# Attention and feed-forward layer on eight cores: stage barriers removed, denominator sums partly on TensorE, context product on GpSimd

**Profiler page.** The page is one execution under the profiler, slowest core; times in us unless marked ns, Lnnn a source line. Parts: engine busy times, 40 slices in busy tenths (PEclk is TensorE's granted clock), DMA queues, the critical chain, the costliest instruction groups (busy, mean ns, idle before and its releaser), DMA issues.

```text
span 3106.8 us, 45173 instructions; the slowest of 8 cores (3099.1 to 3106.8 us)
## 1 busy us (share of the span) xinstructions
PE 2827.6 (91%) x14208; PEld 1181.3 (38%) x14208; DVE 2274.2 (73%) x2623; ACT 1854.2 (60%) x2305; POOL 105.8 (3%) x179
## 2 busy tenths in 40 slices
PE   4999898899999999999999999999999658998884
PEld 2554343343333333333333333333333223443331
DVE  2554455288888888888888888888888834666564
ACT  4663000367767767767767667677677535666663
POOL 0001122000000000000000000000000000000000
PEclk9999999899999999999999999999999989999996
DMA  7445554201011011011011011011012924444432
GB/s 176 169 168 143 151 160 138 51 11 26 18 26 26 18 25 26 13 26 31 13 25 33 13 25 33 11 26 33 11 26 38 170 68 110 133 127 129 133 111 88
DMA packets 215773, 214.37 MB, mean 69 GB/s; under 512 B 179314, under 2 KB 187506, under 8 KB 206323
## 3 DMA queue, kind: packets, MB, share of 16 engines
q1 hardware_dynamic: 160916, 109.13, 13.4%
q0 software_dynamic: 16560, 68.71, 10.7%
q10 hardware_dynamic: 38064, 33.62, 3.4%
HBM read 169.44 MB, written 67.15 MB: 76 GB/s over the span
## 4 chain that ended last, share of the span: by engine, by line
DVE 37%; PE 22%; DVEq 15%; ACT 8%; issue 7%; DMA 6%; SPq 3%; ACTq 2%; POOLq 0%; POOL 0%
DVE acc L649 20%; DVEq L650 9%; DVE rec L666 5%; PE psP L354 5%; PE psA L381 3%; DMA kst<-kernT 3%; SPq L207 3%; PE psC L397 2%; ACT PT L982 2%; PE psC L338 2%; PE psX L338 2%; PE psP L338 2%; PE psD L338 2%; DVEq L556 1%; PE psA L376 1%
## 5 line engine op out<-in xcount | busy, mean ns | idle before, releaser
L649 DVE TENSOR_TENSOR acc<-acc,PT 128x1024 f32<-128x1024 f32 x960 | 1174.2, 1223 | 124.3 <-issue 109.8
L982 ACT ACTIVATE PT<-psA 128x1024 bf16<-128x1024 f32 x1024 | 992.9, 1021 | 444.1 <-PE psA L381 398.8
L381 PE MATMUL psA<-Qh,Kh 128*128 128x512 bf16 x2048 | 534.0, 383 | 0.0
L397 PE MATMUL psC<-PT,Vh 128*128 128x512 bf16 x2048 | 527.3, 380 | 1.0 <-ACT PT L982 1.0
L354 PE MATMUL psP<-h1fm,wK 128*128 128x512 bf16 x1984 | 484.8, 380 | 19.0 <-POOLq L197 19.0
L841 ACT ACTIVATE Kh<-psP,bqkv_sb 128x512 bf16<-128x512 f32 x124 | 85.2, 687 | 363.9 <-PE psP L354 363.9
L397 PEld LDWEIGHTS psC<-PT,Vh 128*128 128x128 bf16 x2048 | 200.7, 98 | 244.1 <-issue 3.7
L354 PEld LDWEIGHTS psP<-h1fm,wK 128*128 128x128 bf16 x1984 | 193.1, 98 | 250.5 <-issue 23.0
L376 PE MATMUL psA<-negr,onesm 1*128 1x512 bf16 x2048 | 203.1, 385 | 69.6 <-ACT PT L982 67.0
L381 PEld LDWEIGHTS psA<-Qh,Kh 128*128 128x128 bf16 x2048 | 158.9, 98 | 239.0 <-issue 118.9
L423 PE MATMUL psA<-wob,cxt 128*128 128x512 bf16 x1024 | 242.5, 401 | 0.0
(11 more groups left out here) (159 smaller groups left out, 2467.8 us busy)
## 6 DMA issues: line engine op xcount, KB each, us to landing
xst<-x SPq DMA_DIRECT2D x32, 1024.0 KB, 5.9
kst<-kernT SPq DMA_DIRECT2D x16, 1024.0 KB
Vh<-vhh SPq DMA_DIRECT2D x16, 1024.0 KB, 7.2
out<-outt ACTq DMA_DIRECT2D x16, 1024.0 KB, 4.9
wv<-wv POOLq DMA_DIRECT2D x4, 2048.0 KB, 24.5
vhh<-vst POOLq DMA_DIRECT2D x32, 256.0 KB, 2.6
wK<-wqk POOLq DMA_DIRECT2D x16, 512.0 KB, 5.1
wQ<-wqk POOLq DMA_DIRECT2D x16, 512.0 KB, 5.1
```

The costliest lines, as they stand in the source:

```text
L381: mm = te.matmul(psA[j // 2][:, (j % 2) * 512:(j % 2 + 1) * 512], Kh[h % 2][:, kc * 128:(kc + 1) * 128], Qh[:, q * 512:(q + 1) * 512], sta ...
L397: mm = te.matmul(psC[:], Vh[h % 2][:, kc * 128:(kc + 1) * 128], PT[u % 2][:, j * 512:(j + 1) * 512], start=(kc == 0), stop=(kc == 31), ski ...
L649: v.tensor_add(acc[:], acc[:], part).then_inc(c_acc, 1)
L982: s.activation(PT[u % 2][:, i * 1024:(i + 1) * 1024], psA[i][:], AF.Exp, scale=SMS).then_inc(a_e, 1)
```

**Starting point.**

| What | us |
|---|---|
| time, median of 3 runs | 3110.35 (3108.57 to 3511.85) |
| the profiled execution: its own time, its span | 3108.44, 3106.8 |
| TensorE busy (matmul) | 2827.6 (91%) |
| VectorE busy | 2274.2 (73%) |
| ScalarE busy | 1854.2 (60%) |
| GpSimd busy | 105.8 (3%) |
| VectorE adding `PT` halves into `acc`, 960 times | 1174.2, 1223 ns each |
| VectorE reciprocal, 64 times | 214.9, 3357 ns each |
| one query block, from the reciprocal at 1241.94 to the next at 1271.61 | 29.67 |
| stages as the trace shows them: values / heads 0 to 14 / head 15 / feed-forward | about 0 to 545 / 556 to 2392 / 2392 to 2513 / 2520 to the end |

**Task.**

```python
def reference(x, Wqkv_w, Wqkv_b, out_w, out_b, kernel, bias):   # x (4, 4096, 2048) f32
    x = x + layernorm(attention(layernorm(x)))    # 16 heads of 128
    x = x + layernorm(ffn(layernorm(x)))
    return x

def attention(h):
    q, k, v = split(h @ Wqkv_w.T + Wqkv_b)
    scores = einsum('bthd,bshd->bhts', q, k) / sqrt(128)
    return einsum('bhts,bshd->bthd', softmax(scores), v) @ out_w.T + out_b

def ffn(x):      # fake_quant: 8 bits, round(x / scale) * scale, scale = max|x| / 127
    y = fake_quant(x, rows) @ fake_quant(kernel, columns) + fake_quant(bias)
    return fake_quant(relu(y), rows)
```

**Patch.** The barriers go; each engine waits instead for the things that it uses. The identity is made by GpSimd in place of DMAs, and the value weights are issued after the first input tile has landed. VectorE adds a unit's 2048 columns in one instruction into a wider `acc` (the wait of the exponential is now for the whole unit), except for the third unit of each block: TensorE sums that one into `psD`, each 512-column quarter with a 32-column stationary of ones into its own group of 32 output partitions, and VectorE adds `psD`/32 while folding. The product context x reciprocal moves to GpSimd, the context stores from SyncE's queue to ScalarE's, the squares for the norms have one buffer in place of two, and the large loads for stage 3 are issued from other places.

```diff
+    TILED = 2
+    def acc_count(u):
+        return 7 * (u // 8) + u % 8 + (1 if u % 8 < TILED else 0)
...
-    def phase_end(eng, k):
-        eng.drain().then_inc(ph, 1)
-        eng.wait_ge(ph, 5 * k)
...
-        for k in range(64):
-            h, q = k // 4, k % 4
-            if q == 0 and 1 <= h < 15:
-                sp.wait_ge(m_d, 32 * h)
-                value_load(sp, h + 1)
-            if k == 60:
-                sp.wait_ge(m_p, group_of(15, 11))
-                kernel_load(sp, 0, DC)
-            sp.wait_ge(c_ctx, k + 1)
-            sp.dma_start(ctxh[h][:, q * 512:(q + 1) * 512], ctxst[k % 2][:]).then_inc(s_ctx[k % 2], 16)
-        sp.wait_ge(s_ctx[0], 512)
-        sp.wait_ge(s_ctx[1], 512)
-        phase_end(sp, 2)
+        for h in range(1, 15):
+            sp.wait_ge(m_d, 32 * h)
+            value_load(sp, h + 1)
+        sp.wait_ge(s_kqs, 256)
+        sp.wait_ge(s_bq, 16)
+        sp.wait_ge(m_p, group_of(15, 11))
+        kernel_load(sp, 0, DC)
...
+    def context_pool(gp, k):
+        gp.wait_ge(c_rec, k + 1)
+        gp.wait_ge(a_cx, k + 1)
+        if k >= 2:
+            gp.wait_ge(s_ctx[k % 2], 16 * (k // 2))
+        gp.tensor_mul(ctxst[k % 2][:], ctxu[:], rec[:]).then_inc(c_ctx, 1)
...
+        gp.wait_ge(c_init, 1)
+        gp.affine_select(idn[:], onesm[:], pattern=[[-1, 128]], compare_op=OP.is_equal, fill=0.0, base=0,
+                         channel_multiplier=1).then_inc(c_id, 1)
+        gp.wait_ge(d_x[0], 16)
         value_weights(wv0, 0)
         value_weights(wv1, 1)
...
+        for k in range(63):
+            context_pool(gp, k)
...
+            if k == 59:
+                gp.wait_ge(m_p, group_of(15, 11))
+                for fg in range(4):
+                    gp.dma_start(wob[:, fg * 8192:(fg + 1) * 8192], wo_d[:, fg * 8192:(fg + 1) * 8192]
+                                 ).then_inc(d_wo, 16)
...
+        if v != TILED:
+            mm.then_inc(m_d, 1)
+    def denominators_pe(te, u):
+        if u >= 8:
+            te.wait_ge(c_den, u // 8)
+        for j in range(4):
+            mm = te.matmul(psD[32 * j:32 * j + 32, :], ones_32[:], PT[u % 2][:, j * 512:(j + 1) * 512],
+                           start=True, stop=True, skip_group_check=True)
         mm.then_inc(m_d, 1)
...
             if u >= 1:
                 context_pe(te, u - 1)
+            if v == TILED + 1:
+                denominators_pe(te, u - 1)
...
     def accumulate_dve(v, u):
-        for i in range(2):
-            v.wait_ge(a_e, 2 * u + i + 1)
-            part = PT[u % 2][:, i * 1024:(i + 1) * 1024]
-            if u % 8 == 0 and i == 0:
-                v.tensor_copy(acc[:], part).then_inc(c_acc, 1)
-            else:
-                v.tensor_add(acc[:], acc[:], part).then_inc(c_acc, 1)
-            v.drain()
+        v.wait_ge(a_e, 2 * u + 2)
+        if u % 8 == 0:
+            v.tensor_copy(acc[:], PT[u % 2][:]).then_inc(c_acc, 1)
+        else:
+            v.tensor_add(acc[:], acc[:], PT[u % 2][:]).then_inc(c_acc, 1)
+        v.drain()
     def denominators_dve(v, k):
+        v.tensor_add(acc[:, 0:1024], acc[:, 0:1024], acc[:, 1024:2048])
+        v.drain()
         v.tensor_add(acc[:, 0:512], acc[:, 0:512], acc[:, 512:1024])
+        v.drain()
+        v.wait_ge(m_d, 8 * k + TILED + 1)
+        v.scalar_tensor_tensor(acc[:, 0:512], psD[:], 1.0 / 32, acc[:, 0:512], OP.mult, OP.add)
...
         v.wait_ge(m_sp, k + 1)
+        if k >= 1:
+            v.wait_ge(c_ctx, k)
         v.reciprocal(rec[:], psX[:]).then_inc(c_rec, 1)
-        v.drain()
-        v.wait_ge(a_cx, k + 1)
-        if k >= 2:
-            v.wait_ge(s_ctx[k % 2], 16 * (k // 2))
-        v.tensor_mul(ctxst[k % 2][:], ctxu[:], rec[:]).then_inc(c_ctx, 1)
...
-            accumulate_dve(v, u)
+            if vv != TILED:
+                accumulate_dve(v, u)
...
-                if u >= 2:
-                    s.wait_ge(c_acc, 2 * (u - 2) + i + 1)
+                if i == 0 and u >= 2:
+                    s.wait_ge(c_acc, acc_count(u - 2))
...
+            if v == 5 and k >= 1:
+                context_store(s, k - 1)
         context_act(s, 63)
-        phase_end(s, 2)
+        s.wait_ge(m_p, group_of(15, 11))
         context_load(s, 0)
+        context_store(s, 63)
+        s.wait_ge(m_d, NU)
```

More of the change, by code:

```diff
@@ L39, in build_program @@
     out_d = nc.dram_tensor("out", [TO, D], F32, kind="ExternalOutput").ap()
-    idh = nc.dram_tensor("idh", [128 * 128], BF16, kind="Internal").ap()
     vhh = nc.dram_tensor("vhh", [32, 128, 2048], BF16, kind="Internal").ap()
@@ L56, in sem2 @@
         return [sem(name + "0"), sem(name + "1")]
-    ph = sem("ph")
-    c_init, d_id, d_bias, c_bias = sem("c_init"), sem("d_id"), sem("d_bias"), sem("c_bias")
+    c_init, c_id, d_bias, c_bias = sem("c_init"), sem("c_id"), sem("d_bias"), sem("c_bias")
     d_x, a_st, c_var, a_rs, c_h1 = sem2("d_x"), sem("a_st"), sem("c_var"), sem("a_rs"), sem("c_h1")
@@ L97, in build_program @@
     onesm = E(nc.sbuf_tensor("onesm", [128, 128], BF16))
-    obr = E(nc.sbuf_tensor("obr", [128, 2048], BF16))
+    obr = E(nc.sbuf_tensor("obr", [128, 512], BF16))
     sxa = E(nc.sbuf_tensor("sxa", [128, 16], F32))
@@ L137, in build_program @@
     PT = pair(st3, "PT", [128, 2048], BF16)
-    sqb = pair(st3, "sqb", [128, 512], BF16)
+    sqb = st3.enter_context(nc.sbuf_tensor("sqb", [128, 512], BF16))
     lnr = st3.enter_context(nc.sbuf_tensor("lnr", [128, 512], F32))
@@ L141, in build_program @@
     ctxst = pair(st3, "ctxst", [128, 512], BF16)
-    acc = st3.enter_context(nc.sbuf_tensor("acc", [128, 1024], F32))
+    acc = st3.enter_context(nc.sbuf_tensor("acc", [128, 2048], F32))
     den_hi = st3.enter_context(nc.sbuf_tensor("den_hi", [128, 512], BF16))
@@ L164, in build_program @@
     bqB = st4.enter_context(nc.sbuf_tensor("bqB", [128, 2048], BF16))
+    x2t = st4.enter_context(nc.sbuf_tensor("x2t", [128, 2048], BF16))
+    qz = st4.enter_context(nc.sbuf_tensor("qz", [128, 2048], BF16))
+    x2r = st4.enter_context(nc.sbuf_tensor("x2r", [128, 2048], BF16))
     cxt = st4.enter_context(nc.sbuf_tensor("cxt", [128, 2048], BF16))
@@ L167, in build_program @@
     y1 = st4.enter_context(nc.sbuf_tensor("y1", [128, 2048], F32))
-    x2t = st4.enter_context(nc.sbuf_tensor("x2t", [128, 2048], BF16))
     xc = st4.enter_context(nc.sbuf_tensor("xc", [128, 2048], F32))
@@ L172, in build_program @@
     zt = st4.enter_context(nc.sbuf_tensor("zt", [128, 2048], F32))
-    qz = st4.enter_context(nc.sbuf_tensor("qz", [128, 2048], BF16))
-    x2r = st4.enter_context(nc.sbuf_tensor("x2r", [128, 2048], BF16))
     outt = st4.enter_context(nc.sbuf_tensor("outt", [128, 2048], F32))
@@ L230, in sync_prog @@
         sp.dma_start(kqh[1920:2048, :], kqs[:]).then_inc(s_kqs, 16)
+        sp.wait_ge(m_v, 128)
+        sp.wait_ge(s_v[0], 16 * 48)
+        sp.wait_ge(s_v[1], 16 * 48)
+        value_load(sp, 0)
+        value_load(sp, 1)
+        for h in range(1, 15):
+            sp.wait_ge(m_d, 32 * h)
+            value_load(sp, h + 1)
         sp.wait_ge(s_kqs, 256)
         sp.wait_ge(s_bq, 16)
-        phase_end(sp, 1)
-        value_load(sp, 0)
-        value_load(sp, 1)
-        for k in range(64):
-            h, q = k // 4, k % 4
-            if q == 0 and 1 <= h < 15:
-                sp.wait_ge(m_d, 32 * h)
-                value_load(sp, h + 1)
-            if k == 60:
-                sp.wait_ge(m_p, group_of(15, 11))
-                kernel_load(sp, 0, DC)
-            sp.wait_ge(c_ctx, k + 1)
-            sp.dma_start(ctxh[h][:, q * 512:(q + 1) * 512], ctxst[k % 2][:]).then_inc(s_ctx[k % 2], 16)
-        sp.wait_ge(s_ctx[0], 512)
-        sp.wait_ge(s_ctx[1], 512)
-        phase_end(sp, 2)
+        sp.wait_ge(m_p, group_of(15, 11))
+        kernel_load(sp, 0, DC)
         kernel_load
@@ L281, in pool_prog @@
         for j in range(4):
-            gp.dma_start(obr[32 * j:32 * j + 1, :], obrow_d[:]).then_inc(d_ob, 16)
+            gp.dma_start(obr[32 * j:32 * j + 1, :], obrow_d[:, j * 512:(j + 1) * 512]).then_inc(d_ob, 16)
         for t in range(32):
@@ L296, in pool_prog @@
             gp.dma_start(vhh[n % 32][:, f0:f0 + 512], vst[n % 2][:, 0:512]).then_inc(s_v[n % 2], 16)
[L297 to L311, removed]
+        gp.wait_ge(m_p, group_of(0, 7))
+        head_weights(wK, 17, d_wk)
+        gp.wait_ge(m_p, group_of(0, 11))
+        head_weights(wQ, 1, d_wq)
+        for k in range(63):
+            context_pool(gp, k)
+            h, q = k // 4, k % 4
+            if q == 1 and h + 2 < H:
+                gp.wait_ge(m_p, group_of(h + 1, 7))
+                head_weights(wK, 18 + h, d_wk)
+            if q == 3 and h + 2 < H:
+                gp.wait_ge(m_p, group_of(h + 1, 11))
+                head_weights(wQ, h + 2, d_wq)
+            if k == 59:
[3 more added lines that the diff above has]
+                                 ).then_inc(d_wo, 16)
+        context_pool(gp, 63)
         gp.dma_start(xres[:], x_in[0:128, :]).then_inc(d_xr, 16)
+        gp.wait_ge(m_d, NU)
```

(36 more changed lines are left out.)

**After the run.** Faster: a run takes 1.6% less time than it did.

The changed kernel takes 3060.0 us (3058.96 to 3060.19) against 3108.6 to 3110.4 us; the ratio is 0.984, 95% interval 0.983 to 0.986. The profiled execution took 3058.96 us, its slowest core 3057.4 us.

The account below looks back on a forecast made before the run. The prediction took TensorE to set the pace in attention, busy 387.47 of 400 us. Its gains, 18 (attention) + 4 (start) + 11 (first barrier) + 16 (last head and handover) = 49 us, gave 3060 us, range 3028 to 3095.

Parts of the forecast that it names:

- VectorE's relief: Attention blocks: half of TensorE's 12.5 us idle per 400 us given to VectorE's lateness, some 0.5 us per block.
- The sum of that term: Attention, 60 blocks: VectorE's lateness removed, less the new matmuls' time, net about -0.3 us per block, -18 us.
- Four column matmuls: Fourth unit of each block: four column groups overlap, 0.35 to 0.4 us together, perhaps 0.15 us of it new.
- VectorE sinks from 29.7 to 27 us of work per block: Attention: VectorE sheds accumulation, gaps and product but gains a wider fold; estimated 27 instead of 29.7 us per block.
- First meeting, -11 us: Barrier before attention: 19.04 us of TensorE idle, of which VectorE's last evictions keep 8; -11 us.
- last head and handover, -16 us: Last head to projection: stores on ScalarE's queue, last four blocks at some 26 us, handover only the load; -16 us.
- Start, -4 us: Kernel start: first tile ready earlier with the early identity, but value weights issued some 6 us later; only -4 us.
- The final stage stays as it is: Final stage, after attention: no change in time expected.
- The way to the slower side: Attention: column matmuls serial, over 1 us per block, ScalarE passing on delays; about 3140 us; chance of slower 0.05.

**Why the prediction came out as it did.**

The main cause: the two meetings of all engines between the stages are gone. Put back alone they cost 26 us, more than half of the 49 us gained: 11.7 us between the values and attention, where TensorE had stood 19.0 us, and 13 to 14 us before the projection, where the first context load was issued only after all had met. The second part needed one more change, the context stores away from the queue of the large loads. Next is VectorE's lateness in attention: with all its former work put back and everything else changed, heads 0 to 14 took 1783.5 us instead of 1771.7 us and the last head 4.7 us more, 16.5 us in all. Some 5 us come from the start; that these are due to the early identity fits the trace, but no run put the old one back alone.

The forecast was 3060 us and the time is 3060.0 us. That is luck in part: in the profiled executions one term came out 6 us smaller than forecast, the others and one that the forecast left out 6 to 7 us larger together, and two of the forecast's steps failed.

- *The step that failed first: VectorE's relief, put at half of TensorE's idle time, "some 0.5 us per block".* In heads 0 to 14 the change gained 11.8 us, not 18. The relief itself was worth 18.2 us or 0.30 us per block, not 30 us: so much shorter is this stage than before with wide sums and the product on GpSimd, but without the new matmuls (1765.3 us). The idle time was the wrong measure, for two reasons. The stretch read, 2000 to 2400 us, runs 12 us into the last head, where TensorE waits about 1 us in each unit; in 1200 to 1600 us the idle time is 9.1 us, not 12.5. And most of it was not VectorE's: in 1730 us of these heads TensorE waited 28.0 us for ScalarE's exponentials, and still 28.5 us with VectorE relieved. VectorE's lateness sat at the norm matmuls, which wait for VectorE to empty their one buffer `psX`: their late starts were worth 17.4 us, of which the waits in the trace show only 7.4 us, the rest being counted as busy time of TensorE.
- *The sum of that term*: 0.5 less 0.15 us in 60 blocks is 21 us; the prediction rounded it to 18.
- *Four column matmuls, 0.35 to 0.4 us together, "perhaps 0.15 us new"*: right. They take 0.40 us, most of it in time in which TensorE had waited for ScalarE anyway (these waits fell from 28.5 to 12.8 us), and the unit grew by 0.11 us; taking them away gave back 6.4 us.
- *VectorE sinks from 29.7 to 27 us of work per block*: right in direction. Its busy share fell from 356.3 to 330.2 of 400 us. What the forecast missed is that the reliefs are redundant: the third unit on TensorE alone (narrow sums, product on VectorE) gives heads 0 to 14 in 1770.3 to 1772.4 us, wide sums and the moved product alone in 1765.3 us, both together in 1771.7 us. Once VectorE is out of the way, more relief buys nothing, and the part that loads TensorE is a loss.
- *First meeting, -11 us*: right, 11.5 us in the profile and 11.7 us when put back; VectorE's last evictions kept 7.6 us of the idle time.
- *The second step that failed: last head and handover, -16 us, credited to the context stores' new queue alone.* The size was near, 19.1 us, of which 4.7 us are VectorE's, and the last blocks ran in about 26 us as forecast. But the second meeting had no term. With the stores on ScalarE's queue and the meeting back, the projection came 14.0 us later in the mean over the cores; with the meeting gone and the stores back behind the loads, 13.6 us later; the two together had cost about as much. The 14 us came only because both went.
- *Start, -4 us*: 5.4 us between the slowest cores. The transposes begin 22 us earlier, and TensorE then waits 10.7 us for the second half of the value weights. Issuing them sooner moved nothing: the second input tile was then ready 9 us later.
- *The final stage stays as it is*: 2.1 us shorter, hardly more than its scatter over the cores.
- *The way to the slower side*, column matmuls one after another: did not occur.

Still open: why single cores ended late in some runs. It is not the column matmuls, since it came with them and without: by 20 to 35 us without them, by 45 to 70 us with them but with narrow sums and the product on VectorE, and also with the meetings back (3139.49 us) and with the value weights issued at once (3116.24 us). The two executions of which there is a trace show part of it. In the last head, while the large transposing loads ran, the product waited 27.7, 46.2 and 68.8 us on the three late cores for a context store to land. These stores took up to 54, 94 and 116 us from issue, against at most 22 us on any core of the changed kernel's profiled execution. What held them up there is not shown. The late core without the column matmuls also had a wait of TensorE of 14.1 us that has no releaser in the trace.

**What to carry to other kernels.**

Before reading an engine's idle time as the price of another engine, choose a stretch that holds one stage only, and ask of each wait whom it was for: here most of TensorE's waits were for ScalarE and stayed, and more than half of what VectorE cost did not show as idle time at all. Look for the buffer that both engines share; here it was the one PSUM buffer of the norms. Where two engines are both near their limit, relieve the one that is late until it is ahead (its accumulations wait for their input), and stop: the next relief that uses the other engine costs (6.4 us here). A meeting of all engines is priced by the gap around it less the result that the next stage needs anyway, and a small store or load that the next stage starts with must not sit in a queue behind 100 us of large loads. Where two such causes hold up the same step, removing one shows nothing; put each back alone to see it.

**What the runs showed of the hardware.**

GpSimd's product and VectorE's accumulation hold each other up. In heads 0 to 14 of the changed kernel the product comes first:

```profile
1222.59 1.26 POOL L272 TENSOR_TENSOR ctxst<-ctxu,rec 128x512 bf16<-128x512 f32 x1 [28.07 <-DVE rec L699]
1222.95 3.05 DVE L675 TENSOR_TENSOR acc<-acc,PT 128x2048 f32<-128x2048 f32 x1 [0.64 <-ACT PT L1015]
1226.28 2.29 DVE L675 TENSOR_TENSOR acc<-acc,PT 128x2048 f32<-128x2048 f32 x1 [0.28 <-ACT PT L1015]
```

Without the column matmuls an accumulation comes first:

```profile
1218.81 2.23 DVE L675 TENSOR_TENSOR acc<-acc,PT 128x2048 f32<-128x2048 f32 x1
1219.17 2.99 POOL L272 TENSOR_TENSOR ctxst<-ctxu,rec 128x512 bf16<-128x512 f32 x1 [25.64 <-DVE rec L696]
1221.20 3.11 DVE L675 TENSOR_TENSOR acc<-acc,PT 128x2048 f32<-128x2048 f32 x1 [0.16 <-issue]
```

The one that starts second takes longer by about what the first still has to run: 3.05 instead of 2.29 us, 2.99 instead of 1.26 us. The Trainium skill, "SBUF — State Buffer", Who interferes with whom, says that a VectorE instruction with two SBUF inputs contends with a GpSimd instruction that reads SBUF, and that the issue order decides who blocks; both pairs agree. In heads 0 to 14 it cost nothing that shows: they take 1771.7 us with it and 1770.3 to 1772.4 us with narrow sums and the product back on VectorE. The last head is 2 us longer with it (113.1 against 110.8 to 111.6 us); how much of that is the contention was not tested.
